# Earlier loads and sums of two weights, GpSimd's weight work inside the maxima pass, and another order around z, in an eight-core transformer block

### What does this kernel compute?

```python
x = x + tanh(g_xattn[0]) * xattn0(layernorm(x), ctx, ctx)     # 8 heads over feature rows, softmax over 256 columns
x = x + tanh(g_ffn[0])   * ffn0(layernorm(x), w1, w2)         # bitlinear -> exact gelu -> bitlinear
x = x + tanh(g_xattn[1]) * xattn1(layernorm(x), ctx, decay)   # scan of ctx, mean over rows, layer norm
x = x + tanh(g_ffn[1])   * ffn1(layernorm(x))                 # router + two LoRA experts per row

def bitlinear(x, w):                                          # of ffn0
    xn = x / norm(x) * sqrt(d)
    sx = 127 / max(abs(xn));  xq = clip(round(xn * sx), -128, 127) / sx
    sw = 1 / mean(abs(w));    wq = clip(round(w * sw), -1, 1) / sw
    return xq @ wq.T

def ffn1(x):                                                  # e: the two best of 8 experts, rw: their weights
    for each of the two experts e:
        x1 = x @ W1.T + B1[e] @ (A1[e] @ x);  x3 = x @ W3.T + B3[e] @ (A3[e] @ x)
        x2 = silu(x1) * x3
        out += rw * (x2 @ W2.T + B2[e] @ (A2[e] @ x2))
```

### What was edited?

Nothing is computed otherwise; operations change places in the engines' lists, and some tiles change their home in memory.

- SyncE loads w1 right after the stores of tile 0's parts, and w2 after those of tile 1 (before: at 32 and 35 us, behind the loads for tile 2). W2 and A2 are loaded once w1 and w2 have been turned into ternary weights, into the memory of w1 and w2, and their halves go where `pack` held tiles 0 and 1.
- ScalarE sums |w1| and |w2| before the first row of maxima, not between exponentials. TensorE totals them with the first turned maxima, VectorE inverts the means after maximum 9 (before: 26), and GpSimd makes both ternary weights before the high halves, then all high halves but the last three.
- After the maxima pass VectorE takes both clamps first; the low halves of W3, B3, W2 and B2 go behind the first quantized rows, B3, W2 and B2 behind `x_turned`.
- TensorE's turns of the attention's sums come one pair earlier. Before and behind z of the first chunk there are more filler matmuls (`busy`), begun at an earlier event. In the second chunk `turn_z` comes behind the last back products of the first three banks, and `route` behind those of the fourth.
- VectorE's statistics of the second chunk come behind the router's work; ScalarE's `center` and GpSimd's `one_hot` move too.

```diff
             store_parts(0, 1)
             store_parts(0, 0)
+            load("w1")
             load_pack(sp, 0, range(0, 3))
...
             store_parts(1, 0)
+            load("w2")
             load_pack(sp, 1, range(3))
...
             sp.wait_ge(sem("neg_in0"), 16)
-            load("w1")
             load_values(1)
-            load("w2")
             load_pack(sp, 3, range(6))
...
-            for n in ("W1", "W3", "B1", "B3", "B2"):
+            load("W1")
+            sp.wait_ge(sem("neg_in1"), 16)
+            for n in ("W3", "B1", "B3", "B2"):
+                load(n)
+            sp.wait_ge(prep("rounded"), 4)
+            for n in ("W2", "A2"):
                 load(n)
...
             copy_values(1)
+            t["ternary"](pool, 0)
+            t["ternary"](pool, 1)
             t["constants"](pool)
             t["high_half"](pool, "A1")
             t["high_half"](pool, "A3")
             copy_values(2)
-            t["high_half"](pool, "W1")
-            t["high_half"](pool, "W3")
-            t["ternary"](pool, 0)
-            t["ternary"](pool, 1)
+            for n in HIGH_POOL[2:6]:
+                t["high_half"](pool, n)
             copy_values(3)
-            t["high_half"](pool, "B1")
-            t["high_half"](pool, "B3")
+            pool.wait_ge(sem("s2_head"), 2 * PER_TILE)
             for n in HIGH_POOL[6:]:
...
             normalize(3)
+            absolute_sum(0)
+            absolute_sum(1)
             copy_maxima(0)
...
-                    if i in (11, 18):
-                        absolute_sum((i - 11) // 7)
...
             def first_chunk():
                 ternary_clamped(0)
+                ternary_clamped(1)
                 low_half("B1")
                 invert(0)
-                for n in ("A1", "A3", "W1", "W3"):
+                for n in ("A1", "A3", "W1"):
                     low_half(n)
...
                 rounded(0)
-                ternary_clamped(1)
+                low_half("W3")
+                x_turned(0)
+                low_half("B3")
                 low_half("W2")
                 low_half("B2")
-                x_turned(0)
-                low_half("B3")
...
                 first_half_turned(0)
-                begin_stats(1)
                 for k in range(2):
                     x_low(0, k)
                 top_two(0)
                 a_low(0, 0)
                 routing_turned(0)
-                for q in range(1, 4):
+                a_low(0, 1)
+                begin_stats(1)
+                for q in range(2, 4):
                     a_low(0, q)
...
-                if n == 26:
+                if n == 9:
                     for j in range(2):
                         inverse_mean(j)
...
                 for q in range(3):
                     back(c, q, range(FT - 2))
-                if e is not None:
-                    turn_z(e)
                 for f in (FT - 2, FT - 1):
                     for q in range(3):
                         back(c, q, (f,))
                 if e is not None:
+                    turn_z(e)
+                back(c, 3, range(FT))
+                if e is not None:
                     route(e)
-                back(c, 3, range(FT))
...
-            need(pe, "rstd", 0, 2)
-            busy(16)
+            need(pe, "mv", 0, 3)
+            busy(24)
             turn_z(0)
-            busy(4)
+            busy(6)
             route(0)
+            busy(8)
```

More of the change, by code:

```diff
@@ L51 @@
            "A2": (FT, ER), "B1": (2, F), "B3": (2, F), "B2": (2, D)}
-HIGH_POOL = ("A1", "A3", "W1", "W3", "B1", "B3", "W2", "A2", "B2")
-LOW_DVE = ("B1", "A1", "A3", "W1", "W3", "W2", "B2", "B3", "A2")
+HIGH_POOL = ("A1", "A3", "W1", "W3", "B1", "B3", "B2", "W2", "A2")
+LOW_DVE = ("B1", "A1", "A3", "W1", "W3", "B3", "W2", "B2", "A2")
 BF16_ONES = struct.unpack("<f", struct.pack("<I", 0x3F803F80))[0]
@@ L148, in wait_for_place @@
                     if k == 2:
-                        pe.wait_ge(prep("total"), 1)
                         pe.wait_ge(prep("sums_sb"), 2)
@@ L287, in sync @@
             sp.dma_start(t["WgT"][:, :, :], t["Wg_dram"]).then_inc(prep("in_last_layer"), 16)
[L288 to L293, removed]
             sp.wait_ge(prep("sums_sb"), 3)
@@ L393, in copy_maxima @@
                 load_maxima(T)
+                if T == 0:
+                    act.wait_ge(prep("total_ps"), 1)
+                    nc.scalar.copy(t["total"][:, :], t["bank"][:, 3, 480:482]).then_inc(prep("total"), 1)
                 if T == 2:
-                    act.wait_ge(prep("total_ps"), 1)
-                    nc.scalar.copy(t["total"][:, :], s2[:, place, 480:482]).then_inc(prep("total"), 1)
                     act.wait_ge(prep("in_linear"), 64)
@@ L587, in turn_maxima @@
                                     ).then_inc(sem("neg_turned"), 1)
+                if T == 0:
+                    pe.wait_ge(prep("sums_sb"), 1)
+                    pe.wait_ge(prep("wsum"), 2)
+                    nc.tensor.matmul(t["bank"][:, 3, 480:482], t["ones"][:, :], t["part"][:, :],
+                                     start=True, stop=True).then_inc(prep("total_ps"), 1)
                 if T == 2:
-                    pe.wait_ge(prep("wsum"), 2)
-                    nc.tensor.matmul(s2[:, place, 480:482], t["ones"][:, :], t["part"][:, :],
-                                     start=True, stop=True).then_inc(prep("total_ps"), 1)
                     t["sums_in"](s2[:, place, 64:64 + 2 * NB])
@@ L602, in values @@
                     if k == 0:
-                        pe.wait_ge(prep("sums_sb"), 1)
+                        pe.wait_ge(prep("total"), 1)
                     if g == 0:
@@ L828, in high_half @@
             pool.wait_ge(prep("in_" + n), 16 * pieces_of(n))
-            if n in ("W2", "B2", "A2"):
-                pool.wait_ge(prep("rounded"), 4)
             nc.gpsimd.tensor_scalar(t[n + "_hi"], nat[n][:, :, :], 0.0, 1.0, ALU.add, ALU.mult).then_inc(prep("high_pool"), 1)
@@ L979, in _ @@
             rate(0, 4)
+            one_hot(0)
             begin_rate(1)
-            one_hot(0)
             experts_chunk(0, 1)
@@ L1159, in _ @@
             second_half_turned(0)
-            center(1)
             gap_exponential(0)
@@ L1164, in _ @@
             spread(0, range(4))
+            center(1)
             load_table(ACT.Silu)
@@ L1525, in second_chunk_between @@
                 elif at == 1:
-                    if s == 4:
+                    if s == 5:
                         first_factors(1)
-                    if s == 5:
                         for j in range(CT):
@@ L1542, in experts_chunk @@
                     begin_max(e)
+                    masked(c, range(4), 1)
                     begin_factors(e)
-                    masked(c, range(4), 1)
                 else:
@@ L1555, in experts_chunk @@
                         second_chunk_between(s, 1)
-                    if c == 0 and s == 4:
+                    if c == 0 and s == 1:
                         low_half("A2")
@@ L1867, in _ @@
             position_sums()
-            pairs(-LEAD, 20)
+            pairs(-LEAD, 19)
             turn_dens(0)
+            pairs(19, 20)
+            turn_nums(0, 0)
             pairs(20, 21)
-            turn_nums(0, 0)
+            turn_nums(0, 1)
             pairs(21, 22)
-            turn_nums(0, 1)
-            pairs(22, 23)
             turn_factors(0)
-            pairs(23, 26)
+            pairs(22, 26)
             sums_out(t["bank"][0:NB, 6, 0:D])
@@ L1947, in program @@
         carve(first, whole("w1", "w2", "W1", "W3", "A1", "A3"))
-        at = carve(first, halves("W2") + [("B2_hi", BF16, WEIGHTS["B2"])] + halves("A2") + [("B2_lo", BF16, WEIGHTS["B2"])])
-        assert at == 4096
+        carve(first, whole("W2"))
+        carve(first, whole("A2"), 2048)
+        at = 4096
         at = carve(first, [("w0", F32, (2, N)), ("w1v", F32, (2, N)), ("wc", F32, (2, N))] +
@@ L1955, in program @@
         carve(pack, [("pack", BF16, (SLOTS, 2, HEADS, D))])
-        carve(pack, whole("W2"))
-        carve(pack, whole("A2"), HEADS * D)
+        carve(pack, halves("W2", "A2", "B2"))
         carve(pack, [("hr", F32, (2, F1)), ("m_hi", BF16, (2, N)), ("m_lo", BF16, (2, N)), ("mask_1", BF16, (4, N))], 2 * HEADS * D)
```

### What did one profiled run look like?

How to read it: one execution, slowest core, us unless ns; L and a number is a source line. 1 busy time by engine, 2 the same in 40 slices (tenths; PEclk the granted TensorE clock), 3 DMA queues, 4 the chain that set the end, 5 groups by cost and what they waited for, 6 DMA issues and landing times. The chain is left out here.

```text
span 246.7 us, 4374 instructions; the slowest of 8 cores (241.1 to 246.7 us)
## 1 busy us (share of the span) xinstructions
PE 189.7 (77%) x1586; PEld 126.2 (51%) x1586; DVE 169.7 (69%) x383; ACT 105.2 (43%) x216; POOL 102.5 (42%) x149
## 2 busy tenths in 40 slices
PE   0074367647979984975678898789759999999995
PEld 0061122224335321263455677568748778888884
DVE  6879896663688989688876758856935482454661
ACT  8220034965675784490135496306350171423300
POOL 5558720025599841133330336537721004465500
PEclk9999999996599996599768999979986999999999
DMA  5484979999644003000000000000000010000001
GB/s 146 112 231 110 208 174 255 226 355 296 193 151 123 31 11 84 3 0 0 1 0 3 0 4 0 0 3 1 0 3 0 0 45 0 3 1 1 3 0 45
DMA packets 13092, 17.41 MB, mean 71 GB/s; under 512 B 2109, under 2 KB 8830, under 8 KB 13070
## 3 DMA queue, kind: packets, MB, share of 16 engines
q1 hardware_dynamic: 12654, 16.67, 24.8%
q10 hardware_dynamic: 416, 0.46, 0.8%
HBM read 14.89 MB, written 2.16 MB: 69 GB/s over the span
## 5 line engine op out<-in xcount | busy, mean ns | idle before, releaser
L523 DVE TENSOR_REDUCE neg_max<-bank 128x4 f32<-128x1024 f32 x32 | 37.5, 1219 | 14.1 <-PE bank L548 14.0
L453 ACT ACTIVATE probs<-bank 128x512 f32<-128x512 f32 x64 | 35.2, 598 | 26.1 <-PE bank L548 24.2
L1617 PE MATMUL bank<-probs,halves 128*128 128x256 bf16 x336 | 40.3, 276 | 0.0
L548 PE MATMUL bank<-pack 64*128 64x256 bf16 x256 | 28.7, 341 | 11.4 <-DVE neg_max L523 6.0
L1617 PEld LDWEIGHTS bank<-probs,halves 128*128 128x128 bf16 x336 | 33.2, 99 | 4.2
L1617 PE MATMUL bank<-early,halves 128*128 128x256 bf16 x216 | 30.0, 289 | 4.6 <-DVE probs L1209 3.2
L1617 PE MATMUL bank<-first 128*128 128x256 bf16 x252 | 31.3, 287 | 1.3 <-issue 1.3
L1617 PEld LDWEIGHTS bank<-first 128*128 128x128 bf16 x252 | 25.8, 103 | 5.6 <-issue 1.5
L548 PEld LDWEIGHTS bank<-pack 64*128 64x128 bf16 x256 | 10.9, 106 | 34.1 <-DVE neg_max L523 11.6
L609 PE MATMUL bank<-probs,values 128*32 128x256 f32 x256 | 24.3, 461 | 2.9 <-ACT rest_of L430 2.7
L1617 PEld LDWEIGHTS bank<-early,halves 128*128 128x128 bf16 x216 | 20.6, 103 | 11.6 <-DVE probs L1209 5.2
(11 more groups left out here) (220 smaller groups left out, 311.1 us busy)
## 6 DMA issues: line engine op xcount, KB each, us to landing
pack<-parts_scratch SPq DMA_DIRECT2D x21, 128.0 KB, 4.2
first<-in_L_ffn_w_dram SPq DMA_DIRECT2D x8, 256.0 KB, 6.7
first<-in_L_ffn_W_dram SPq DMA_DIRECT2D x8, 224.0 KB, 7.5
spare<-in_L_ffn_B_dram SPq DMA_DIRECT2D x8, 224.0 KB, 9.4
parts_scratch<-early SPq DMA_DIRECT2D x8, 192.0 KB, 3.6
rows<-in_rows_dram SPq DMA_DIRECT2D x4, 256.0 KB, 4.5
pack<-in_L_ffn_W_dram SPq DMA_DIRECT2D x3, 256.0 KB, 3.3
pack<-in_L_ffn_A_dram SPq DMA_DIRECT2D x3, 256.0 KB, 3.5
```

Source lines behind the costliest of these rows:

```text
L453: nc.scalar.activation(probs[:, i % PROBS, :, :].rearrange("p a q -> p (a q)"), s2[:, place_of_head[i] % 3, :], ACT.Exp, scale=SCALE).then ...
L523: nc.vector.tensor_reduce(neg_max[:, T % 2, :, h, :, 0], s1[:, 2 * (n % 2):2 * (n % 2) + 2, :].rearrange("p b (m l) -> p b m l", m=2), AX. ...
L548: return nc.tensor.matmul(out, pack[rows, T, side, h, k * P:(k + 1) * P], pack[rows, T, 1 - side, h, :], start=True, stop=True)
L1617: last = mm(out, lhs[a], rhs[b], start=start and i == k == 0, stop=stop and 3 * i + k == n - 1, skip_group_check=True)
```

### How long did it take before?

| what | value |
|---|---|
| median of 3 runs | 248.03 us (247.96 to 248.03) |
| the profiled execution: time, span of its slowest core | 248.46 us, 246.7 us |
| busy share of the span: TensorE, VectorE, ScalarE, GpSimd | 77%, 69%, 43%, 42% |
| granted TensorE clock, 40 to 60, 60 to 80, 80 to 100 us | 0.92, 0.83, 0.86 |
| granted clock, 120 to 130, 180 to 200, 200 to 247 us | 0.67, 0.83, 1.00 |
| TensorE busy, 80 to 100, 110 to 120, 180 to 200, 200 to 220 us | 14.79, 5.46, 18.29, 20.00 us |
| share of the DMA engines' time, 0 to 40, 40 to 60, 60 to 80 us | 0.67, 1.03, 0.55 |

### What did the forecast say?

It took the maxima pass, the VectorE-GpSimd-TensorE chain to the first quantized product, then TensorE in the token part to set the end. Sum: 7.0 - 2.5 + 2.6 + 2.5 + 3.5 = 13.1 us, so 235 us, range 229 to 242.

### Did it help?

Run time went down by 3.6%.

The changed kernel took 239.33 us in the median of 4 runs (237.96 to 248.04), against 248.0 us; the ratio is 0.9641, with a 95% interval of 0.9576 to 0.9706. In the run of 248.04 us the cores of one half of the chip ran at a lower granted clock, and the ratio leaves it out. The profiled execution took 238.49 us, with spans of 232.1 to 236.7 us over the cores (before: 241.1 to 246.7).

What follows compares the result with a forecast made beforehand.

Steps and rivals of the forecast that it cites:

- The order around z: Second chunk: the 2.70 us wait for z is filled with products and the low clock behind it goes, 3.5 us back.
- The maxima pass: VectorE's score maxima: 7 us back from moving ScalarE's sums ahead of the first exponential, against 2.5 us lost to earlier loads.
- the granted clock from 60 to 80 us: Maxima pass: with the sums out of the exponentials, TensorE should idle less and the granted clock, 0.83, should rise.
- the overlap: Front: w1 and w2 landing (6.7 us a piece) mostly overlaps the stores that the score operands await; 2.5 us lost.
- The chain behind the pass: Maxima pass to first quantized product: VectorE gains about 5 us, TensorE only its own 2.65 us wait; 2.6 us in the sum.
- the moved low halves: Chain behind the pass: halves moved behind x_turned cost roughly what those ahead of it save.
- The filler around the first z: First chunk around z, where 24 LoRA products took 5.28 us: more filler matmuls and later statistics give 2.5 us back.

### Why was the prediction right in its direction and its range, and wrong in how the time comes about?

The main cause of the gain is that two waits of TensorE in the expert products, with the low clock behind them, went away. Of 9.7 us of span that fell away in the mean of the cores, 6.4 us fell there: 3.8 us behind the new order around the second chunk's z (the normalized row that feeds the router), and 2.6 us in a step that VectorE had crowded. Another 3.7 us came from the chain between the maxima pass and the first quantized product. The front, where most of the edits lie, gave nothing by the end of the pass: the maxima pass became 5.15 us shorter from the first exponential on, which came 5.57 us later.

- **The order around z.** The prediction took 3.5 us for the wait of 2.70 us for z and the low clock behind it. From the first back product to the end the kernel went from 71.3 to 67.5 us. With this order alone in the kernel before, it took 67.3 to 67.5 us on every core, and with the old order in the changed kernel (and one other edit undone, which acts ahead of this stretch) 70.7 us. This step was right, in cause and size.
- **The maxima pass.** The prediction took 7 us back, since ScalarE's sums leave the exponentials, and gave 2.5 us for the loads of w1 and w2 ahead of the score operands, most of it overlapped with the stores that the operands await. The pass from the first exponential on became 5.15 us shorter; until the first exponential it took 5.57 us more. This term was mis-sized most: 4.5 us expected, -0.4 us measured. Nor did the granted clock from 60 to 80 us rise, as was expected: its mean over the cores is 0.85 in both kernels.

  The step that failed is the overlap. On core 1 the loads of tile 0's operands were issued at 12.1 us and first used at 22.4 us; on core 2 of the kernel before, issued at 10.9 us and used at 17.0 us. In the mean tile 0 started 4.7 us later, and tile 1 followed it by 11.7 us, as before (11.3). The stores were not free of it either: the last one that tile 1's loads await took 6.8 us to land, and 3.5 us before. With only w1 put behind tile 0's operands, tile 0 started 3.2 us earlier, but tile 1 waited for its own operands and started as late as ever, and the kernel took 238.87 us, as with the load ahead. With both loads behind tile 1's operands, tile 1's first maximum came at 29.3 us (34.3 us in the changed kernel, 29.2 us before), but on core 7 w2 then landed at 41 us, the exponentials waited for its sum, and the kernel took 240.47 us, no faster. So the price hangs on the 2 MB and on sums that stand ahead of the exponentials, and in all three places tried it was paid. No run put the sums back between the exponentials of the changed kernel, so how much of the 5.15 us is theirs is not shown.

  The Trainium skill's page "DMA: Bandwidth & Descriptors" says in "Queues, rings and completion order" that each DMA engine consumes the descriptors of a ring in their order. The trace does not show that order as the cause of the delay: tile 0's loads on ScalarE's queue, which does not hold w1, took 7.1 us to land, and those behind w1 on SyncE's queue 7.3 us (before 3.9 and 3.4 us, means over the cores).
- **The chain behind the pass.** The prediction gave VectorE 5 us less, and TensorE only its own wait of 2.65 us, with the moved low halves neutral. VectorE reached the attention's sums 9.95 us behind the pass on core 1, not 14.3 us as on core 2 before (82.14 - 72.19 against 86.70 - 72.40; means over the cores 9.96 and 14.7 us), and TensorE's wait went to nothing on every core. GpSimd's conversion of B1 ended at 59.0 to 66.3 us, inside the pass, and at 72.2 to 76.8 us before. The low halves were not neutral: before, those of W2 and B2 held back the copy that feeds the first quantized product; from the transposes to that product it takes 1.3 us now, not 2.7. Measured 3.7 us instead of 2.6. No run undid this part; it is read from the two traces. Within it a price appeared that the prediction lacked: the clamps of the ternary weights took 1.90 to 2.17 us each beside GpSimd's conversion of W2 and A2 on seven cores (on core 0 the second took 0.68 us); before, the first took 0.68 to 1.58 us and the second 0.69 us. On the Trainium skill's page "SBUF — State Buffer", "Who interferes with whom" names a port pair that VectorE in its faster modes and GpSimd share, the one that issues first blocking the other for a whole instruction. The clamps' times agree with it: on core 1 the second clamp ended 0.54 us behind GpSimd's second conversion.
- **The filler around the first z.** The prediction took 2.5 us for more filler, from first LoRA products of 5.28 us on one core; over the cores they took 4.1 to 5.3 us. From z to the second chunk's transposed rows it took 17.0 us in the mean, not 17.4. The step assumed that the filler lasts until z; but 24 fillers take 2.8 us at the full clock, and z comes 5.3 us after they begin. On five cores part of the fillers ran at the low clock, they lasted 4.1 to 4.5 us, and z to the transposed rows took 15.9 us. On three cores they ended 2.48 us early, z to the LoRA products took 5.4 us instead of 3.0, and z to the transposed rows 18.8 to 18.9 us, more than before. With 36 fillers in place of 24 z to the LoRA products took 2.97 to 3.03 us on all eight cores.
- **What the prediction missed.** In the kernel before, VectorE did two things in the same step of the expert products (step 4), the second chunk's `first_factors` (small operations on its scale factors) and the low half of the weight A2. TensorE waited 2.44 us, and the next 12 products took 2.12 us instead of 1.47. The change moved both away from that step. With only A2's half moved in the kernel before, the stretch from the second chunk's transposed rows to the first back product took 30.2 us, not 33.7. With A2's half put back in the changed kernel (together with the old order around z, which acts later), so that only `first_factors` had left the step, it took 31.1 us, and with both moved 31.1 us again, because `first_factors` makes a wait of 1.85 us in the next step. With `first_factors` put back into its old step and A2's half still away, it took 30.2 us.

That the time of 239.33 us lies in the range is in part luck. The front and the filler were to give 7.0 us that they did not give (4.5 + 0.4 and 2.5 - 0.4), and the 2.6 us that were missed and the 1.1 us more in the chain made up for about half of that. Of the 13.1 us of the forecast 9.7 us fell away in the mean of the cores, and 8.7 us in the time, which is that of the slowest core; so it lies 4.3 us above the forecast of 235. The changed kernel with `first_factors` back in its old step and 36 fillers took 237.08 us.

### What carries over to other kernels?

A load that is issued "in the shadow" of another transfer is not free if latency-critical stores and loads are in flight beside it: look at when the next consumer's operands land, and at the consumer after that, before counting the overlap. Where one engine feeds another step by step, small side work is worth placing so that no step holds more of it than fits: in step 4 of the expert products one piece fitted, and two cost 3.5 us (33.7 against 30.2 us). And filler that is to hold a clock has to be counted at the full clock and reach close to the instruction that it warms for.

### What did the runs show of the hardware?

The same 24 fillers lasted 2.79 us on one core and 4.08 us on another of the same execution, as part of them ran at the low clock there, and the core with the faster filler was the slower one afterwards: its router products took 1.71 us, not 1.06. Between the fillers and z TensorE had idled 2.48 us on the first core and 1.20 us on the second. A wait of 2.44 us in the expert products was followed by products at a low clock (a granted clock of 0.91 from 160 to 180 us on core 2), a wait of 1.85 us in the next step by none (1.00). With the loads of w1 issued just ahead, loads of 128 KB took 7.1 to 7.3 us to land in the mean, on the queue that held w1 and on the one that did not; in the kernel before they took 3.4 to 3.9 us. VectorE's maxima, which read PSUM, took 1.22 us with GpSimd at work beside them and without, while its clamps took 0.68 to 2.17 us.
